# SiLU gates, B spread by TensorE and C products on GpSimd in a two-layer decoder kernel, with new instruction orders

## The chip, the cores and the metric

The kernel runs on all 8 cores of one Trainium2 chip, with no traffic between cores. The metric is the device time of one execution in microseconds, that of the slowest core, lower is better. Engines: PE is TensorE (products and transposes), DVE is VectorE, ACT is ScalarE, POOL is GpSimd, SP issues the DMAs.

## The reference

The input x is 4 sequences of 256 tokens, 256 wide; a context of 4 x 256 x 64 comes with it. Six steps follow, each `x = layernorm(x + step(x))`:

```python
# 1 selective scan: E = 512 channels, N = 16 states
hidden, gate = split(x @ W_in)                       # each E wide
hidden = silu(causal_conv4(hidden) + conv_bias)
dt, B, C = split(hidden @ W_x)                       # 128, N, N wide
dts = softplus(dt @ W_dt + b_dt)
state[e, n] = exp(dts[e] * A[e, n]) * state[e, n] + dts[e] * B[n] * hidden[e]   # over the tokens
y[e] = sum_n C[n] * state[e, n]
out = ((y + hidden * D) * silu(gate)) @ W_out
# 2 attention by the Gram matrix of the projected context, normalised scores, softmax
# 3 mixture of 8 experts, best 2, width 176, and a shared branch of width 352: silu(x Wg) * (x Wu) @ Wd
# 4 gated recurrence h = f * h + i, per channel, RMS-normalised, gated, projected
# 5 adjacency: scores of the context with itself, the best 76 of 256 per row kept, made symmetric, mixed in
# 6 mixture of 8 experts, best 2, width 128, and a shared branch of width 256
```

## The kernel before, in words

Each core owns 128 tokens. A sequence's second half needs the recurrences of its first half, so every core works on two units of 128 tokens: HIST (the tokens before its own; zeros and masked out by flags on cores that own a first half) and OWN. HIST goes through steps 1 to 3 and the recurrence of step 4; OWN goes through all six. Everything is float32, and the trace shows two passes of TensorE for each product.

**The scan.** Channels lie on partitions, in four tiles of 128; a scan step works on one state n of one unit, 128 x 512 values. Per state: ScalarE makes `dA = exp(dts * a)` into PSUM (four instructions, ring of 2 banks, L891); GpSimd makes `dbu = du * B[n]` (L548, ring of 4), with row B[n] copied to all partitions by a DMA through `b_dram` in four parts of four states; VectorE runs the scan (L1131) into a ring `st` of 4; TensorE transposes the state (L573) into one of two `h_bank`s. Then C[n], a value per token and so per partition after the transposes, is applied either by VectorE, which accumulates into `acc` (L1143, L1146; the states in `VEC_STATES`), or by ScalarE, which writes `hc` (L902; ring of 3), and TensorE adds it into `y_bank` with an identity product (L746). `JOIN` adds `y_bank` to `acc` on VectorE (L1151). For OWN, GpSimd also adds the state carried over from HIST to the first column (L553) and keeps the last columns of HIST (L528).

**Softplus.** `z = dt @ W_dt + b_dt` in a bank (L684 bias, L687 product); ScalarE takes Abs (L858), Exp of the negative (L860), Ln of one plus that (L863); VectorE adds max(z, 0) (L1076) and makes `du` (L1081).

**Feed-forward.** `Mlp` cuts the up products into five chunks (0, first layer, 352 columns) or three (1, second, 512 and 256). For each chunk: gate product G, Tanh of the halved gate on ScalarE (L819), `(tanh + 1) * gate` on VectorE (L1030), product U, weighting by router weights on VectorE (L1043), transposes T, down product D.

**Roots.** The inverse square roots of the norms are powers on GpSimd (L504), each behind a variance from VectorE.

**Top-k.** `adj` steps 2 to 11 for each half take MAX8 (L1090) and replace those values (L1093); they are independent of x and stand wherever the order puts them.

**Order.** Each engine runs one list, written out by hand as strings in `ORDER`: each letter takes the next step of one chain (p: HIST up to its scan, q: OWN up to its scan, g: gates, a: adjacency, s: scans, e: sums over states, 0 and 1: the layers of HIST and OWN). `BANK` names the PSUM bank of each product, `WARM` how many warm-up products on zeros TensorE makes ahead of a step (L584, L739). All waits are semaphores; an engine's list is run strictly in order. Input DMAs are issued by SP in the order of `loads`, in numbered parts with a semaphore each.

Of the kernel before, what the change touches and what calls it, by code (L numbers as in the profile page):

```python
# [34 lines left out]
KEEP_STEP = N - 4  # L35
B_PARTS = 4
# [50 lines left out]
VEC_STATES = {HIST: (1, 3, 5, 7, 9, 11, 13, 14, 15), OWN: (1, 4, 7, 10, 13, 14, 15)}  # L87
ACT_STATES = {g: [n for n in range(N) if n not in VEC_STATES[g]] for g in UNITS}

JOIN = {g: VEC_STATES[g][-2] for g in UNITS}  # L90
assert all(ACT_STATES[g][-1] < JOIN[g] for g in UNITS)


def chains():

    pre = [("hid", u, k) for u in UNITS for k in HID[u]] + [("conv", HIST, k) for k in HID[HIST]]
    pre += [("pre", HIST, k) for k in range(4)]
# [8 lines left out]
    def layer0(u):  # L106
# [12 lines left out]
        "ppppqaqppppqpqqssssassseesese0esseesgesaseesseseeassgs0asse00aease100e0ess0seaasee0es0eeaasa0ae00as0",  # L119
        "sseea0aes0aaqsaea0s0s00010110010110a0010a00a1111101ea11ae1111111111011a11p1100011a1111110e1111111111",  # L120
        "1111111",
    ],
    "dve": [
        "pppppspqqpepppssssesseeseaeqqsaseeqsqeseaessseeasesegesss0s0seese00s0s0s0eese00es0eses0s000sees0ees0",
        "eseg0e1aa0a010110a010a101010101aaa01a0a1101a1110a1a110111a111a011aaa1a10saaa1110010a1111111111111111",
        "1111111",
    ],
    "act": [
        "ppqpppqppsapqppqssqssesseeseeseseseaqseess0sseseesasgseasees0se00ss1ee0sa0seges00esa0eea0ses00ease0a",
        "s0e0ses0a00a00100110001ea1110010a100s11011111111a0a11111a1a1111100110011aa0a111a1111e111111a111a1a11",  # L130
        "1a11aae",
    ],
    "pool": [
        "saassesspsasaasass00sss1peaeesssseesspessaaespspsspaqsas00sp01g0seasss00e0000sss1000aa1e0pqa01e11100",
        "0a0ee01ae0eee11e0e0a1aea1p1a1qe1aee1q11a11e001e0q10e010110111a01pa0e111a11111111se1111e011e111e11111",
        "1ga010q",
    ],
}
BANK = [int(c) for c in "726105476252012111022002002230427647543721075475362030747641202502516227643761241"]
# [4 lines left out]
    ('G0_0', 0): 2,  # L144
    ('G0_0', 1): 1,
    ('T0_2', 0): 2,
    ('cT', 0): 10,
    ('cT', 1): 4,
    ('dt', 0): 3,
    ('hid0', 0): 17,  # L150
    ('hid1', 0): 3,
    ('scan', 0, 10): 2,
    ('scan', 0, 11): 2,
    ('scan', 0, 12): 5,
    ('scan', 0, 2): 1,
    ('scan', 0, 4): 3,
    ('scan', 1, 1): 1,
    ('scan', 1, 3): 4,
    ('scan', 1, 6): 2,
    ('sim', 0): 5,  # L160
    ('ss', 1): 7,
    ('x5T', 1): 14,
    ('z', 1): 1,
# [1151 lines left out]
```

## Time and profile before

| | us |
|---|---|
| median of 3 runs | 163.43 |
| lowest | 162.69 |
| profiled execution | 164.93 |
| its span on the slowest core, core 7 | 163.1 |
| spans of the other cores | 159.2 to 162.1 |

| engine | busy us of 163.1 |
|---|---|
| TensorE (matmul) | 147.1 |
| VectorE | 124.3 |
| ScalarE | 85.0 |
| GpSimd | 56.7 |

The busy time of TensorE holds the warm-up products, and matmul ends are modelled. The difference of 1.83 us between the execution and the span is what lies around the span.

### The profile page before, as it was taken

What the parts mean: (1) busy time and instruction counts of PE and PEld (TensorE: products, weight loads), DVE (VectorE), ACT (ScalarE), POOL (GpSimd) and SP (SyncE); (2) the same over time, 40 slices, a digit from 0 to 9 for tenths busy, and PEclk for the clock granted to TensorE, in tenths of its full rate; (3) what the DMA queues carried; (4) which work ended last, traced back from release to release, by engine and by line L of the source; (5) the groups of instructions that cost most, each with busy time, mean ns of one, the idle gap of its engine ahead of it and who ended that gap; (6) DMA issues with size and microseconds to landing.
All of it is one profiled execution on the core that took longest, in us unless ns stands there. A gap on an engine that the chain in (4) does not pass through costs nothing.

```text
span 163.1 us, 2547 instructions; the slowest of 8 cores (159.2 to 163.1 us)
## 1 busy us (share of the span) xinstructions
PE 147.1 (90%) x794; PEld 109.7 (67%) x794; DVE 124.3 (76%) x298; ACT 85.0 (52%) x228; POOL 56.7 (35%) x100
## 2 busy tenths in 40 slices
PE   7979999998989987879699999899999897699980
PEld 7968989864565675556356768676688797534860
DVE  0049135999999999999999999999999795526512
ACT  3036849999999999968683231223421321021400
POOL 1002139995898899749300011100200101200001
PEclk9999999999999999999999999999999999959999
DMA  2891088399999800000000899200000000000000
GB/s 65 172 314 41 26 141 287 67 220 252 306 317 371 322 8 0 0 0 2 2 0 6 249 296 301 118 0 0 6 0 0 0 4 0 0 0 0 0 0 32
DMA packets 8414, 16.02 MB, mean 98 GB/s; under 512 B 1009, under 2 KB 4945, under 8 KB 8018
## 3 DMA queue, kind: packets, MB, share of 16 engines
q1 hardware_dynamic: 8402, 15.87, 33.2%
q8 instruction: 6, 0.10, 0.3%
q14 instruction: 6, 0.05, 0.1%
HBM read 15.72 MB, written 0.15 MB: 97 GB/s over the span
## 4 chain that ended last, share of the span: by engine, by line
PE 41%; DVE 23%; issue 18%; POOL 9%; DMA 5%; SPq 1%; ACT 1%; DVEq 0%; POOLq 0%
PE work L602 9%; DVE scan_space L1131 7%; POOL scan_space L548 6%; PE h_bank L602 6%; DMA xT<-in_xT 5%; PE dA L602 5%; PE dA L643 4%; PE h_bank L573 3%; DVE bst L951 2%; PE h_bank L584 2%; PE y_bank L746 2%; DVE acc L1146 2%; PE work L584 1%; SPq L469 1%; PE y_bank L602 1%
## 5 line engine op out<-in xcount | busy, mean ns | idle before, releaser
L548 POOL TENSOR_TENSOR scan_space<-du,scan_space 128x512 f32<-128x512 f32 x32 | 40.5, 1269 | 6.9 <-DMA scan_space<-b_dram 6.3
L1131 DVE TENSOR_TENSOR_SCAN scan_space<-dA,scan_space 128x512 f32<-128x512 f32 x32 | 38.2, 1212 | 3.9 <-ACT dA L891 3.9
L891 ACT ACTIVATE dA<-dts,a_neg 128x127 f32<-128x127 f32 x128 | 38.9, 356 | 0.8 <-DVE scan_space L1131 0.6
L504 POOL TENSOR_TENSOR roots<-variances,mhalf 128x1 f32<-128x1 f32 x11 | 6.1, 553 | 67.1 <-DVE variances L964 60.1
L573 PEld LDWEIGHTS h_bank<-ident,scan_space 128*128 128x128 f32 x128 | 14.6, 141 | 10.2 <-issue 6.0
L573 PE MATMUL h_bank<-ident,scan_space 128*128 128x128 f32 x128 | 19.0, 276 | 1.3 <-DVE scan_space L1131 0.7
L746 PE MATMUL y_bank<-hc,ident 128*128 128x512 f32 x32 | 16.2, 593 | 0.0
L902 ACT ACTIVATE hc<-h_bank,c_cols 128x512 f32<-128x512 f32 x16 | 10.8, 672 | 0.0
L1146 DVE SCALAR_TENSOR_TENSOR acc<-h_bank,c_cols,acc 128x512 f32<-128x512 f32 x14 | 10.3, 733 | 0.0
L1060 DVE SCALAR_TENSOR_TENSOR cv<-y_bank,channel,cv 128x127 f32<-128x127 f32 (+2 forms) x6 | 1.6, 339 | 10.4 <-ACT cv L837 10.4
L584 PE MATMUL work<-warmth 128*128 128x128 f32 x72 | 9.3, 276 | 0.0
L584 PEld LDWEIGHTS work<-warmth 128*128 128x128 f32 x72 | 8.7, 192 | 0.3 <-issue 0.2
L584 PE MATMUL y_bank<-warmth 128*128 128x128 f32 x38 | 7.4, 377 | 1.0 <-POOL warmth L506 1.0
L584 PEld LDWEIGHTS y_bank<-warmth 128*128 128x128 f32 x38 | 7.2, 289 | 1.0 <-POOL warmth L506 1.0
L1090 DVE MAX8 m<-wk 128x8 f32<-128x256 f32 x18 | 7.5, 419 | 0.0
L796 ACT ACTIVATE h_t<-work 128x384 f32<-128x384 f32 (+2 forms) x7 | 3.3, 473 | 7.2 <-PE work L573 7.2
L739 PEld LDWEIGHTS h_bank<-warmth 128*128 128x128 f32 x40 | 5.3, 191 | 2.5 <-issue 1.3
L739 PE MATMUL h_bank<-warmth 128*128 128x128 f32 x40 | 6.0, 280 | 0.9 <-ACT hc L902 0.9
L602 PE MATMUL work<-wu,xsT 128*128 128x352 f32 x20 | 6.7, 459 | 0.0
L796 ACT ACTIVATE xsT<-work 128x256 f32<-128x256 f32 x4 | 1.5, 384 | 9.8 <-PE work L573 9.6
L1093 DVE MATCH_REPLACE8 wk<-m,wk 128x256 f32<-128x256 f32 x16 | 6.5, 409 | 0.0
L643 PE MATMUL work<-wd,h_t 128*128 128x256 f32 x28 | 6.5, 379 | 0.0
(285 smaller groups left out, 290.5 us busy)
## 6 DMA issues: line engine op xcount, KB each, us to landing
scan_space<-b_dram SPq DMA_DIRECT2D x8, 256.0 KB, 5.7
wu<-in_wu SPq DMA_DIRECT2D x5, 352.0 KB, 10.1
wd<-in_wd SPq DMA_DIRECT2D x4, 384.0 KB, 11.4
wg<-in_wg SPq DMA_DIRECT2D x4, 352.0 KB, 10.2
scan_space<-in_wg SPq DMA_DIRECT2D x1, 1280.0 KB, 8.3
scan_space<-in_wu SPq DMA_DIRECT2D x1, 1280.0 KB, 12.2
scan_space<-in_wd SPq DMA_DIRECT2D x1, 1280.0 KB, 15.0
w_in<-in_w_in SPq DMA_DIRECT2D x2, 256.0 KB, 5.2
```

The source lines that it names most:

```text
L548: gp.tensor_tensor(tile, du[:, u], b_rows[:, u, k:k + 1, :].to_broadcast([P, ET, P]), ALU.mult).then_inc(s["dbu_ready"], 1)
L573: return nc.tensor.transpose(dst, src, ident[:, :])
L584: mm(work[i][:, 0:P], warmth[:, :], warmth[:, :], start=True, stop=True)
L602: last = mm(t[:, col:col + width], lhs(c), rhs(c), start=(c == 0), stop=(c == depth - 1))
L643: last = mm(t[:, 0:H], h_t[lay][u][:, i, :], w[:, j, :], start=(i == 0), stop=(i == f.k_tiles - 1))
L739: mm(h_bank[i % H_BANKS][:, 0:P], warmth[:, :], warmth[:, :], start=True, stop=True)
L746: last = mm(y_bank[:, :], ident[:, :], hc[:, (hc_at[u, k] - 1) % HC_RING, :], start=False, stop=(k == ACT_STATES[u][-1]))
L891: last = A(dA[i % DA_RING][:, t, 1:P], dts[:, u, t, 1:P], ACT.Exp, scale=a_neg[:, t, k:k + 1])
L902: A(hc[:, (at - 1) % HC_RING, :], h_bank[(u * N + n) % H_BANKS][:, :], ACT.Copy, scale=c_cols[:, u, n:n + 1]).then_inc(s["hc_done"], 1)
L1090: kept[lt] = mark(V.max(out=m8[:, lt, :], in_=src[:, lt, :]))
L1131: V.tensor_tensor_scan(st[:, i % ST_RING].rearrange("p t l -> p (t l)"), dA[i % DA_RING].rearrange("p t l -> p (t l)"), dbu[:, i % DBU_RIN ...
L1146: V.scalar_tensor_tensor(out=acc[:, u], in0=h, scalar=cn, in1=acc[:, u], op0=ALU.mult, op1=ALU.add).then_inc(s["acc_done"], 1)
```

## The change

- **SiLU.** `SILU = {HIST: False, OWN: True}`. For OWN, in both feed-forwards, ScalarE applies Silu itself with the norm's root as scale and releases the bank; VectorE's `(tanh + 1) * gate` pass is gone, and the weights lose their factor of a half (`quad`, `half` are not made for OWN; `half_b` stays for the second router).
- **B by TensorE.** The first three states of HIST (`FRONT = 3`): TensorE spreads the rows of B over all partitions with a column of the identity, broadcast, as weights, into bank `bb`; VectorE makes their `dbu` from it. GpSimd starts at state 3; the DMA parts of B for HIST become (3,5), (5,8), (8,12), (12,16).
- **Softplus of HIST.** VectorE takes min(z, 20) in place of Abs; ScalarE takes Exp and Ln of that; VectorE takes the max of z and the result. OWN keeps the old form.
- **C on GpSimd.** For the OWN states 1, 4, 7, 10, 13 (`C_STATES`), GpSimd multiplies the state in `st` by row C[n], spread by a sixth DMA, in place; TensorE transposes and halves it straight into `y_bank` with `half_ident`. VectorE accumulates for HIST 1, 3, 5, 8, 11, 13, 14, 15 (before: 1, 3, 5, 7, 9, 11, 13, 14, 15) and OWN 3, 11, 14, 15 (before: 1, 4, 7, 10, 13, 14, 15).
- **Loads.** `channel` (convolution taps and biases, A, D) gets a part of its own, `CHAN`, ahead of the second half of the hidden columns of `w_in`.
- **Orders.** New `ORDER`, `BANK` and `WARM`. On VectorE, the first top-k round of each half comes into the scans of HIST, OWN's gate before most of OWN's scans, HIST's second weighting (U1) behind the last scan, U3 between `out` 4 and 5. On TensorE, `bb` ahead of z, HIST's G2 behind the last scan's transposes, HIST's last down product ahead of OWN's router product, the adjacency transposes ahead of the HIST projections of step 4. Warm-ups before x5T 17 instead of 14, before `ss` 9 instead of 7, before `hig` and `logit1` 1 instead of none; before `cT` of HIST none instead of 10, before `dt` of HIST none instead of 3.

```diff
+SOFTPLUS_LINEAR = 20.0
+SILU = {HIST: False, OWN: True}
+FRONT = 3
+B_CUTS = {HIST: (FRONT, FRONT + 2, 8, 12, N), OWN: (0, 4, 8, 12, N)}
...
-VEC_STATES = {HIST: (1, 3, 5, 7, 9, 11, 13, 14, 15), OWN: (1, 4, 7, 10, 13, 14, 15)}
+VEC_STATES = {HIST: (1, 3, 5, 8, 11, 13, 14, 15), OWN: (3, 11, 14, 15)}
+C_STATES = {HIST: (), OWN: (1, 4, 7, 10, 13)}
...
+                if stage == "sum" and k in C_STATES[u]:
+                    i = u * N + k
+                    if k == C_STATES[u][0]:
+                        pool.wait_ge(s["c_loaded"], 16)
+                    pool.wait_ge(s["scan_done"], i + 1)
+                    at = C_AT[u, k] - 1
+                    gp.tensor_tensor(st[:, i % ST_RING], st[:, i % ST_RING], c_rows[:, at:at + 1, :].to_broadcast([P, ET, P]),
+                                     ALU.mult).then_inc(s["hp_ready"], 1)
...
+                if stage == "bb" and k == 0:
+                    t = claim("bb", u)
+                    pe.wait_ge(loaded[IDENT], part_size[IDENT])
+                    pe.wait_ge(*read("bc", u))
+                    for n in range(FRONT):
+                        last = mm(t[:, n * P:(n + 1) * P], ident[0:2 * N, n:n + 1].to_broadcast([2 * N, P]),
+                                  b_t[:, u * P:(u + 1) * P], start=True, stop=True)
+                    fill(last, "bb", u)
...
+                if stage == "sum" and k in C_STATES[u]:
+                    pe.wait_ge(s["hp_ready"], C_AT[u, k])
+                    for e in range(ET):
+                        last = mm(y_bank[:, e * P:(e + 1) * P], st[:, (u * N + k) % ST_RING, e, :], half_ident[:, :], start=False,
+                                  stop=(k == last_y[u] and e == ET - 1))
+                    last.then_inc(s["hp_used"], 1)
...
+                    if SILU[u]:
+                        if c == 0:
+                            act.wait_ge(*root(*(("xat0", u, 3), ("hgrn", u, 6))[lay]))
+                        A(h_tok[lay][u][:, f.lo[c]:f.hi[c]], work_bank(f"G{lay}_{c}", u)[:, 0:f.hi[c] - f.lo[c]], ACT.Silu,
+                          scale=root_at(roots, *(("xat0", 3), ("hgrn", 6))[lay], u))\
+                            .then_inc(work_read[use[f"G{lay}_{c}", u][0]], 1)
+                        return
...
+                    dve.wait_ge(*full("z", u))
+                    V.tensor_scalar(za[:, u].rearrange("p t l -> p (t l)"), work_bank("z", u)[:, :], SOFTPLUS_LINEAR, None,
+                                    ALU.min).then_inc(s["z_limited"], 1)
...
+                    else:
+                        release(V.tensor_tensor(flat_dt, work_bank("z", u)[:, :], soft, ALU.max), "z", u)
...
+                if stage == "bb" and k > 0:
+                    dve.wait_ge(s["du_ready"], 1)
+                    dve.wait_ge(*full("bb", u))
+                    rows_b = work_bank("bb", u)[:, (k - 1) * P:k * P].unsqueeze(1).to_broadcast([P, ET, P])
+                    last = V.tensor_tensor(dbu[:, (k - 1) % DBU_RING], du[:, u], rows_b, ALU.mult)
```

## Rows read from the trace of the kernel before

**Rows 1.** List of cores: span and mean granted TensorE clock.

```profile
core 7: 163.1 us, clock 0.990
```

**Rows 2.** Timeline, core 7, up to the first scan: start, duration, idle before.

```profile
17.11 1.15 PE L684 MATMUL y_bank<-ones_row,b_dt 1*128 1x128 f32 x8
17.21 0.27 ACT L796 ACTIVATE b_t<-dA 32x128 f32<-32x128 f32 x1 [0.71 <-PE dA L602]
...
19.47 0.58 ACT L858 ACTIVATE za<-y_bank 128x512 f32<-128x512 f32 x1
...
22.14 0.69 DVE L1081 TENSOR_TENSOR du<-dts,hs 128x512 f32<-128x512 f32 x1
...
23.07 4.95 POOL L548 TENSOR_TENSOR scan_space<-du,scan_space 128x512 f32<-128x512 f32 x4 [6.28 <-DMA scan_space<-b_dram]
...
24.04 2.38 ACT L891 ACTIVATE dA<-dts,a_neg 128x127 f32<-128x127 f32 x8
```

**Rows 3.** Instructions of two lines: least, median, greatest ns, first and last start.

```profile
L1131 DVE TENSOR_TENSOR_SCAN scan_space<-dA,scan_space x32: 1194/1212/1225, 25.3 to 85.8; 128x512 f32<-128x512 f32 x32
...
L1188 DVE TENSOR_TENSOR es<-es x2: 153/519/885, 68.9 to 102.5; 128x1 f32<-128x1 f32 x2
```

**Rows 4.** Windows, core 7: length, busy PE, PEld, DVE, ACT, POOL, granted clock.

```profile
25.30:88.00 62.70, 57.01 (x310) 38.94 (x310) 60.56 (x87) 56.15 (x164) 46.36 (x72) 1.00 0.45 138
88.00:126.00 38.00, 37.45 (x168) 27.70 (x167) 36.10 (x122) 10.02 (x23) 3.11 (x6) 1.00 0.34 104
...
53.50:87.00 33.50, 29.14 (x145) 19.07 (x143) 32.86 (x58) 27.73 (x83) 21.02 (x32) 1.00 0.10 35
```

**Rows 5.** Window of the tail, core 7, TensorE alone: length, busy, granted clock.

```profile
142.40:147.00 4.60, 4.60 (x9) 0.63 0.00 0
```

**Rows 6.** Groups by form, core 7: busy us, mean ns, idle before.

```profile
L548 POOL TENSOR_TENSOR scan_space<-du,scan_space 128x512 f32<-128x512 f32 x32 | 40.5, 1269 | 6.9 <-DMA scan_space<-b_dram 6.3
...
L1146 DVE SCALAR_TENSOR_TENSOR acc<-h_bank,c_cols,acc 128x512 f32<-128x512 f32 x14 | 10.3, 733 | 0.0
L1090 DVE MAX8 m<-wk 128x8 f32<-128x256 f32 x18 | 7.5, 419 | 0.0
...
L1030 DVE SCALAR_TENSOR_TENSOR h_tok<-h_tok,work 128x352 f32<-128x352 f32 x3 | 1.5, 498 | 0.0
```

**Rows 7.** Timeline, core 7, where OWN's first feed-forward starts.

```profile
104.06 0.41 PE L573 MATMUL y_bank<-ident,row 128*128 128x128 f32 x2 [0.18 <-DVE row L968]
...
105.04 1.45 PE L602 MATMUL h_bank<-wg,xsT 128*128 128x360 f32 x4 [0.34 <-ACT xsT L796]
...
107.32 0.54 ACT L819 ACTIVATE h_tok<-h_bank,half 128x352 f32<-128x352 f32 x1
...
110.38 0.58 DVE L1043 SCALAR_TENSOR_TENSOR h_tok<-h_tok,quad,dA 128x352 f32<-128x352 f32 x1
```

**Rows 8.** Timeline of ScalarE, core 7, around the third table load.

```profile
49.99 1.28 ACT L842 ACT_TABLE_LOAD   x1
51.29 0.60 ACT L842 ACTIVATE sg<-work 128x512 f32<-128x512 f32 x1
```

**Rows 9.** Timeline, core 7, the tail.

```profile
137.00 3.29 PE L584 MATMUL work<-warmth 128*128 128x128 f32 x28
140.97 0.44 PE L573 MATMUL work<-ident,row 128*128 128x128 f32 x2 [0.69 <-DVE row L968]
...
142.41 3.02 PE L602 MATMUL y_bank<-scan_space,xsT 128*128 128x512 f32 x4
...
160.43 0.54 DVE L972 TENSOR_SCALAR row<-dA,mv,roots 128x256 f32<-128x256 f32 x1 [0.66 <-POOL roots L504]
```

**Rows 10.** Timeline, core 1, the same two places of the tail.

```profile
141.32 1.96 PE L602 MATMUL y_bank<-scan_space,xsT 128*128 128x512 f32 x4
...
157.64 0.54 DVE L972 TENSOR_SCALAR row<-dA,mv,roots 128x256 f32<-128x256 f32 x1 [0.66 <-POOL roots L504]
```

More of the change, by code:

```diff
@@ L137 @@
     ],
 }
-BANK = [int(c) for c in "726105476252012111022002002230427647543721075475362030747641202502516227643761241"]
+BANK = [int(c) for c in "1302647572012126021222122120246210640375627114156246106214363723505252752076470634"]
 WARM = {
[L144 to L152, printed above, removed]
+    ('att', 0): 2,
+    ('bb', 0): 2,
+    ('cT', 1): 5,
+    ('dt', 1): 1,
+    ('gram', 0): 2,
+    ('hid0', 0): 18,
+    ('hid1', 0): 4,
+    ('hig', 1): 1,
+    ('logit1', 1): 1,
+    ('scan', 0, 1): 2,
+    ('scan', 0, 10): 1,
@@ L153 @@
     ('scan', 0, 11): 2,
-    ('scan', 0, 12): 5,
+    ('scan', 0, 12): 1,
+    ('scan', 0, 15): 3,
+    ('scan', 0, 16): 2,
     ('scan', 0, 2): 1,
-    ('scan', 0, 4): 3,
-    ('scan', 1, 1): 1,
-    ('scan', 1, 3): 4,
     ('scan', 1, 6): 2,
[L160 to L163, printed above, removed]
+    ('scan', 1, 7): 2,
+    ('scan', 1, 9): 2,
+    ('sim', 0): 2,
+    ('ss', 1): 9,
+    ('x1T', 0): 1,
+    ('x5T', 1): 17,
+    ('yT', 0): 4,
 }
@@ L512, in _ @@
                 gp.memset(h_tok[0][u][:, F0.total:F0.k_tiles * P], 0.0)
+            pool.wait_ge(loaded[CHAN], part_size[CHAN])
             pool.wait_ge(loaded[IDENT], part_size[IDENT])
+            gp.tensor_scalar(half_ident[:, :], ident[:, :], 0.5, None, ALU.mult)
             for t in range(ET):
@@ L978, in ffn @@
                     rs = root_at(roots, "xat0", 3, u)
-                    V.tensor_scalar(quad[u][:, :], rs, rs, 0.5, ALU.mult, ALU.mult)
-                    V.tensor_scalar(half[u][:, :], rs, 0.5, None, ALU.mult).then_inc(su["half_ready"][u], 1)
+                    if not SILU[u]:
+                        V.tensor_scalar(quad[u][:, :], rs, rs, 0.5, ALU.mult, ALU.mult)
+                        V.tensor_scalar(half[u][:, :], rs, 0.5, None, ALU.mult).then_inc(su["half_ready"][u], 1)
                     dve.wait_ge(*full("G0_0", u))
@@ L1025, in ffn @@
                     release(normalize(work_bank(f.stage, u)[:, 0:H], f.stage, f.sum, rows_in + 1, u), f.stage, u)
+                elif k != 0 and k[0] == "G" and SILU[u]:
+                    pass
                 elif k != 0 and k[0] == "G":
@@ L1123, in _ @@
                         dve.wait_ge(s["dA_ready"], i + 1)
-                        dve.wait_ge(s["dbu_ready"], i + 1)
+                        if i == FRONT - 1:
+                            dve.wait_ge(*read("bb", HIST))
+                        elif i < FRONT:
+                            dve.wait_ge(s["front_ready"], i + 1)
+                        else:
+                            dve.wait_ge(s["dbu_ready"], i + 1 - FRONT)
                         if u == OWN:
@@ L1127, in _ @@
                         if i >= ST_RING:
-                            dve.wait_ge(s["h_full"], i - ST_RING + 1)
+                            before = divmod(i - ST_RING, N)
+                            if before in C_AT:
+                                dve.wait_ge(s["hp_used"], C_AT[before])
+                            else:
+                                dve.wait_ge(s["h_full"], turned_at[before])
                         if ST_RING <= i < N + ST_RING:
```

153 lines of the change are left out of this document (89 added, 64 removed).

## The prediction

> **What bounds the kernel now.** I read the list of cores first, then the windows by stage, the timeline at the joins, and the groups by form for prices. Core 7 is the slowest, 163.1 us [rows 1]; the profiled execution took 164.93 us, so 1.83 us lie around the span. Four stages have four limits.
>
> Up to the first scan a chain over all engines sets the time: step-size product z, softplus, du, then dA on ScalarE [rows 2]; the first scan starts at 25.3, the last at 85.8 [rows 3]. In the scans, 25.3 to 88, VectorE is busy 60.56 of 62.70 us, ScalarE 56.15, TensorE 57.01, GpSimd 46.36 [rows 4]: VectorE is the bound, with ScalarE close behind. From 88 to 126 TensorE is busy 37.45 of 38.00 and VectorE 36.10: TensorE is the bound, with 0.55 us free, and VectorE's top-k rounds fill the holes of a latency chain. From 126 a serial chain runs through the recurrence, and the last feed-forward is dense on TensorE, part of it at the low level of the clock on core 7 (granted 0.63 of 2.4 GHz on average in 142.4 to 147, a mixture of the two levels) [rows 5]. A gain on VectorE counts only in the second stage; on TensorE only in the third and the last.
>
> **Start: B by TensorE, min in softplus: +0.3 us.** Before, z's bias products start at 17.11, earlier than b_t is out of PSUM at 17.48 (17.21 + 0.27) [rows 2]. The new order puts the three row-spreading products of B ahead of z. They wait for b_t, then are six passes of a small contraction; the nearest row is the bias products, eight in 1.15, so 0.14 each and 0.8 in all. So z's own products start at 18.3, 1.2 late. ScalarE's Abs (0.58) becomes VectorE's min, nearest the accumulation that reads a 128x512 bank, 0.73 [rows 6]: +0.15, and I allow 0.05 for crossing engines. du was over at 22.83 (22.14 + 0.69) and is now over at 24.2. VectorE then makes two dbu tiles itself, 0.69 each as du, and the scan can go at 25.6: +0.3. Why not more: the old scan waited for dA, which ScalarE began at 24.04 behind evacuations for the other unit [rows 2]; these now lie inside z's longer chain. GpSimd's wait for the DMA of B (6.28, over at 23.07) goes, but dA was late, not dbu, so it pays nothing. The channel constants now load ahead of W_in's second half; on core 7 the later half of xT would still hold the own unit's convolution. Bounds -0.7 (the convolutions start earlier where the constants were last, and half of du's and dbu's chain hides) to +1.4 (z's and min's delay undiluted).
>
> **Scans: -0.6 us.** VectorE's work between first and last scan: sixteen accumulations become twelve, 4 x 0.73 = -2.9; the third dbu is made here, +0.7; two top-k rounds move in, each a MAX8 of 0.42 and a replace with its load of about as much, 0.85, so +1.7; the own gate moves ahead of the last scan and one weighting of two passes behind it, which cancel [rows 2, 6]. Net -0.5. VectorE idles 2.14 us in this stage [rows 4]; the moved round and dbu fill some of the first waits, but ScalarE now does two evacuations of about Abs's size between the first dA tiles and so delays the fourth scan: I take -0.7 for filled holes. Against it stand +0.6 for GpSimd. Its five new products, priced as its dbu at 1.27 [rows 6], are 6.35 us; in 53.5 to 87 it is busy 21.02 of 33.50 [rows 4], so they fit on average (27.4 of 33.5). ScalarE loses two scaled copies in the own unit and gains one in the history unit. TensorE drops five sets of transposes into h_bank and writes as many sets of products into y_bank. None of this is on the path as long as VectorE is. Bounds -3.5 (all 2.9 and part of the idle time) and +3 (GpSimd or a state slot late).
>
> What the rows show of GpSimd against VectorE: L1188, one column wide, takes 153 ns once and 885 once, and the long one, at 68.9, fell into the dbu products [rows 3]. The Trainium skill, "SBUF — State Buffer", section "Who interferes with whom", says that a VectorE operation with two SBUF inputs and a GpSimd operation that reads SBUF exclude each other for a whole instruction. By this rule, which this row agrees with, more GpSimd work lengthens such small steps; the scan reads dA from PSUM, and its 1212 ns stand.
>
> **From the last scan to the own unit's second transpose: +0.5 us.** The history unit's third gate product (nearest row 1.45, of 360 columns [rows 7]) stood before the last scan's transposes and now comes after, in a stage where TensorE has nothing free; and on VectorE a weighting comes between the statistics and the centred row. One or the other partly lies in holes: 0 to 1.45, I take 0.5.
>
> **After x2T: -0.5 us.** After these transposes (104.06, 0.41 long) TensorE came to the router and gate product at 105.04 only [rows 7]; the history unit's last down product now stands in that hole. All of 105.04 - 104.47 = 0.57 is covered; bounds 0 and -0.6.
>
> **Own feed-forward gates as SiLU: 0.** In the first layer five VectorE passes of 0.50 [rows 6] go, 2.5 us; in the second, three. But 104.5 to 126 is TensorE's, and in the last stage its products follow each other without waiting for the weightings: off the path, as for the two top-k rounds that went earlier. Bounds 0 and -0.6. What SiLU adds is a table load, once, after the own unit's router Exp: 1.28 [rows 8]. Tanh, Square and copies after it need no further one if the loaded set has them; if not, each is 1.28 more. It lies beside the small router steps of VectorE, which end where the weighting starts, at 110.38. The gate function started at 107.32 and takes 0.54 [rows 7]; with the load ahead it ends at 109.14, in time. Cover gone, it costs up to 1.28. The load at 49.99 ends at 51.27 and Tanh starts at 51.29 [rows 8]: nothing else is seen. The Trainium skill, "ScalarE: Activation LUTs", section "What ACT_TABLE_LOAD costs", gives 2.66 us for a switch, with a drain; by its figure the SiLU would end at 110.5 and the weighting be 0.1 late, behind TensorE still. The trace shows no such drain.
>
> **Tail: -1.7 us.** In core 7 the last feed-forward takes from 142.41 to the start of VectorE's last pass, 160.43, 18.02 us; in core 1 from 141.32 to 157.64, 16.32: the low clock costs 1.70 us [rows 9, 10]. Ahead of it 28 warm-up passes take 137.00 to 140.29, 0.118 each, and the transposes start at 140.97 [rows 9], a hole of 0.68 which three more pairs (0.70) close; one pair more goes into the hole before the router product, two more before the sum of squares. They end about when the input is there, so they delay nothing beyond 0.02. I expect full clock on every core: -1.7, bounds -1.7 and 0. The mirrored adjacency transposes move into a hole ahead of the history projections: 0.
>
> **Sum** for the profiled execution: +0.3 - 0.6 + 0.5 - 0.5 - 1.7 = -2.0, 164.93 to 162.9. The median, 163.43, lies 1.5 lower. Since the dip belongs to the tail of any late core, I take it to be in the median too: 163.43 - 2.0 = **161.4 us**.
>
> **Rivals.** (A) The forecast, 160.3 to 162.4: 0.47. (B) VectorE's relief is paid out: its net -0.5 and all 2.14 us of idle time come off the scans (in place of -0.6) and TensorE, with more done earlier, takes back the +0.5. That is -2.6 + 0.6 - 0.5 = -2.5: 158.9. For: TensorE has 5.7 us free there [rows 4]. Against: its block from 88 on cannot shrink. 0.24. (C) The clock dips all the same, since the holes around the sum of squares and the router stay: 161.4 + 1.7 = 163.1. 0.18. (D) Slower: GpSimd becomes the bound of the own unit's scans. Its queue is in order; a C product waits for its scan, and the next dbu product and the next root stand behind it, while a state's slot is free only when TensorE has used the product. It decides once waits eat the 6.1 us that GpSimd has over (33.5 - 27.4); then all five products, 6.35 us, lie on the path: 161.4 + 6.35 = 167.7. Against: dbu has four slots ahead. 0.07. (E) The exclusion as a mechanism here: each of the five products meets one two-input step of VectorE and holds it 0.73 (885 - 153), 3.7 at most, less the 0.6 in the sum: 164.5. They will not all meet one. 0.04.
>
> **Chances.** Two per cent is about what a measurement of this kernel can tell from no change: 160.16 to 166.70. Faster: B and a corner of A, 0.27. Slower: D, 0.07. Same: 0.66. The range 158.6 to 164.0 takes in A, C and most of B, leaves out D, E and B's best end; A's own is 160.3 to 162.4.
>
> **What would show it.** First scan on the slowest core at 25.6, with z and min later, not dbu. From first to last scan start 60 us instead of 60.5, no wait of a scan on GpSimd above 1 us. From x2T of the own unit to the end of that feed-forward unchanged within 0.6. One more table load of 1.28, with no wait of TensorE behind it. Granted clock 1.0 through the last feed-forward, 16.3 us long, on all cores. I am wrong if the scan stage moves by more than 2 us or the clock still dips.

## The result and the profile after

The changed kernel took 165.95 us in the median of 20 executions, the kernel before 163.39 us on the same chips. The plain medians stand 1.6% apart. The ratio is 1.0116, 95% interval 1.0082 to 1.0149: slower, where 161.4 and a gain were forecast; it leaves out eight executions of the changed kernel, 167.2 to 167.6 us, which lie more than 1.5% above its fastest. The slowest core of these eight spans 165.4 or 165.5 at a mean clock of 0.962.

The profiled execution took 165.83 us. List of cores of the changed kernel, span and mean granted clock (the kind of row in [rows 1]):

```profile
core 0: 161.0 us, clock 0.987
core 1: 164.0 us, clock 0.977
core 2: 162.0 us, clock 0.989
...
core 6: 160.0 us, clock 0.995
```

The spans come in steps, and the steps go with stretches of TensorE's lower clock level, called falls below. From the page of its slowest core, core 1, the granted clock in 40 slices:

```profile
PEclk9999967799999999999999999999999999999999
```

The fall that the kernel before had in the last feed-forward [rows 5] is gone, and there is a new one where it had none, in the sixth to eighth slice (20.5 to 32.8 us). Windows of the start on core 1 (us, PE busy, granted clock, DMA share, GB/s):

```profile
16.00:20.00 4.00, 4.00 (x31) 1.00 0.14 38
20.00:24.00 4.00, 4.00 (x21) 0.57 0.94 229
24.00:28.00 4.00, 4.00 (x25) 0.86 0.45 155
28.00:32.00 4.00, 4.00 (x23) 0.71 0.72 230
```

TensorE was busy throughout, before the fall too. By slices of 1 us the clock is at 0.50, the 1.2 GHz level, in 21 to 23 and in 27 to 30. Cores 1 and 4 had this; cores 0, 2, 3 and 5 had another such fall at 73 to 79; cores 6 and 7 had none.

Distances between marks, in us (hs of HIST is the start of ScalarE's Silu for hidden; x2T's row is the centred row that TensorE transposes ahead of a unit's first feed-forward; the end is the start of VectorE's last pass). Before is core 1, which had no fall before the end; after are a core of each kind:

| | before, core 1 | after, core 0 | after, core 2 | after, core 1 |
|---|---|---|---|---|
| hs to first scan | 11.02 | 11.12 | 11.12 | 11.92 |
| first to last scan | 60.52 | 60.83 | 62.42 | 63.20 |
| last scan to x2T's row | 17.62 | 18.49 | 18.54 | 18.48 |
| from there to the norm of the first feed-forward | 24.96 | 24.12 | 24.12 | 24.12 |
| to the first gate product of the last | 14.02 | 14.02 | 14.02 | 14.02 |
| to the end | 16.32 (18.02 on cores 0, 4, 5 and 7) | 16.32 | 16.32 | 16.32 |

Core 0's fall comes at 75 to 79, when HIST's first gate product is nearly done, and costs it nothing. So where the clock stays up at the places that matter, the change costs 0.1 in the start and 0.3 in the scans, nothing more in sum up to the last feed-forward, and gives back the 1.7 of the tail; where it falls in the start it costs 3.2 more (0.8 up to the first scan and 2.4 in the scans), where it falls before the gate product 1.6. A core with both would span about 165.5, as the slowest cores of the eight executions left out do. No profile of the changed kernel shows such a core, but e9 below does: its core 0 has hs + 11.91 and 64.8 in the scans. So 1.0116 is the smaller figure of what the change costs.

How the low clock gets from TensorE to the scans is read on ScalarE. Timeline of ScalarE, core 1, changed kernel:

```profile
21.98 0.28 ACT L850 ACTIVATE dt<-work 128x128 f32<-128x128 f32 x1 [0.22 <-PE work L639]
23.75 0.27 ACT L850 ACTIVATE b_t<-work 32x128 f32<-32x128 f32 x1 [1.49 <-PE work L639]
23.92 1.22 ACT L956 ACTIVATE dA<-dts,a_neg 128x127 f32<-128x127 f32 x4
25.45 0.60 ACT L850 ACTIVATE sim<-work 128x512 f32<-128x512 f32 x1 [0.31 <-PE work L750]
25.94 1.23 ACT L956 ACTIVATE dA<-dts,a_neg 128x127 f32<-128x127 f32 x4
28.12 0.60 ACT L921 ACTIVATE za<-work 128x512 f32<-128x512 f32 x1 [0.95 <-PE work L733]
```

Between the first dA tiles stand evacuations of other products: dt and bc of OWN, sim, z of OWN, kv. dA is ready to go at 22.5 (du starts at 22.45), but stands behind bc, whose product with dt's took 3.65 us at the low clock and 2.05 on core 0. VectorE on the same core shows the price, scan by scan:

```profile
25.18 1.22 DVE L1223 TENSOR_TENSOR_SCAN scan_space<-dA,scan_space 128x512 f32<-128x512 f32 x1 [0.72 <-ACT dA L956]
27.20 1.22 DVE L1223 TENSOR_TENSOR_SCAN scan_space<-dA,scan_space 128x512 f32<-128x512 f32 x1 [0.80 <-ACT dA L956]
...
30.54 1.22 DVE L1223 TENSOR_TENSOR_SCAN scan_space<-dA,scan_space 128x512 f32<-128x512 f32 x1 [0.68 <-ACT dA L956]
32.70 1.22 DVE L1223 TENSOR_TENSOR_SCAN scan_space<-dA,scan_space 128x512 f32<-128x512 f32 x1 [0.94 <-ACT dA L956]
34.95 2.39 DVE L1223 TENSOR_TENSOR_SCAN scan_space<-dA,scan_space 128x512 f32<-128x512 f32 x2 [0.38 <-ACT dA L956]
```

3.5 us of waits, against 0.5 on core 0. In the kernel before, dt and bc of OWN stood ahead of dA too, but dA then came in pairs with only z of OWN between them.

The second place is VectorE's own list. TensorE on core 2, before HIST's router and gate product:

```profile
72.19 0.41 PE L610 MATMUL work<-ident,row 128*128 128x128 f32 x2 [1.15 <-DVE row L1033]
73.16 2.47 PE L639 MATMUL work<-wg,xsT 128*128 128x360 f32 x4 [0.57 <-ACT xsT L850]
```

It idles 1.15 and 0.57, the clock is at its lower level right after, and the gate product takes 2.47 instead of 1.45 [rows 7]. VectorE's rmx waits for that product and the next scan stands behind rmx: 1.22 us idle there on core 2, 0.42 on core 0. This wait is 0.80 of the 1.6 us that core 2 loses to core 0. The other 0.77 is the small step behind it, which took 0.22 on core 0. VectorE and GpSimd, core 2:

```profile
75.87 0.99 DVE L1050 TENSOR_TENSOR rnmx<-rmx,roots 128x1 f32<-128x1 f32 x1
75.58 1.27 POOL L576 TENSOR_TENSOR scan_space<-du,scan_space 128x512 f32<-128x512 f32 x1
```

Both end within 0.01 us of each other. So a delay of VectorE here also changes which of its small steps meet a GpSimd product.

Two such small steps of VectorE on core 0, and the row of the tail:

```profile
69.69 1.21 DVE L1279 TENSOR_TENSOR er<-es,roots 128x1 f32<-128x1 f32 x1
...
79.45 0.93 DVE L1060 TENSOR_TENSOR wf<-sc,rest 128x8 f32<-128x8 f32 x1
...
158.30 0.54 DVE L1037 TENSOR_SCALAR row<-dA,mv,roots 128x256 f32<-128x256 f32 x1 [0.67 <-POOL roots L529]
```

One-column and eight-column steps last 1.21 and 0.93, where the same lines outside the scans take 0.16 and 0.17. L1279 too ends with a GpSimd product (69.61, 1.28 long). The last row answers to [rows 10]: 16.32 after the first gate product at 141.98, on every core.

### The profile page after: what moved, and what is told of

Its sections match the earlier page's. It is cut to its first block, busy times and chain, and to the rows that moved or that the text cites. A ratio compares the mean times of both kernels' runs of the same rounds, so it can differ in the third digit from the quotient of the medians.

```text
span 164.0 us, 2574 instructions; the slowest of 8 cores (159.8 to 164.0 us)
## 1 busy us (share of the span) xinstructions
PE 150.2 (92%) x814; PEld 114.3 (70%) x814; DVE 121.4 (74%) x287; ACT 85.4 (52%) x227; POOL 60.2 (37%) x103
## 4 chain that ended last, share of the span: by engine, by line
PE 46%; DVE 19%; issue 15%; POOL 15%; ACT 2%; POOLq 1%; DVEq 0%; ACTq 0%
POOL scan_space L576 10%; PE work L639 7%; PE work L621 6%; PE h_bank L639 6%; DVE scan_space L1223 6%; PE dA L639 4%; PE y_bank L680 4%; PE h_bank L680 4%; PE h_bank L621 2%; PE work L610 2%; PE h_bank L610 2%; POOL scan_space L589 2%; DVE h_tok L1110 1%; DVE bst L1016 1%; PE y_bank L800 1%
## 5 line engine op out<-in xcount | busy, mean ns | idle before, releaser
L576 POOL TENSOR_TENSOR scan_space<-du,scan_space 128x512 f32<-128x512 f32 x29 | 36.9, 1274 | 9.6 <-DMA scan_space<-b_dram 8.3
L529 POOL TENSOR_TENSOR roots<-variances,mhalf 128x1 f32<-128x1 f32 x11 | 6.1, 556 | 60.7 <-DVE variances L1029 52.0
L621 PE MATMUL work<-warmth 128*128 128x128 f32 x70 | 13.1, 353 | 1.0 <-POOL warmth L531 1.0
L1127 DVE SCALAR_TENSOR_TENSOR cv<-work,channel,cv 128x128 f32<-128x128 f32 (+3 forms) x18 | 4.8, 340 | 9.8 <-ACT cv L899 9.8
L850 ACT ACTIVATE h_t<-work 128x384 f32<-128x384 f32 (+1 forms) x8 | 3.7, 463 | 7.9 <-PE work L610 7.9
L639 PE MATMUL work<-wg,xsT 128*128 128x352 f32 (+1 forms) x20 | 6.9, 468 | 0.6 <-ACT xsT L850 0.6
L589 POOL TENSOR_TENSOR scan_space<-scan_space,c_rows 128x512 f32<-128x512 f32 x5 | 6.4, 1276 | 1.2 <-DVE scan_space L1223 1.2
L639 PE MATMUL h_bank<-wu,xsT 128*128 128x352 f32 x20 | 6.7, 459 | 0.0
L800 PEld LDWEIGHTS y_bank<-hc,ident 128*128 128x128 f32 x30 | 4.9, 190 | 2.4 <-ACT hc L967 1.2
L680 PE MATMUL y_bank<-wd,h_t 128*128 128x256 f32 x28 | 6.5, 379 | 0.0
L680 PE MATMUL h_bank<-wd,h_t 128*128 128x256 f32 x28 | 6.4, 379 | 0.0
## 6 DMA issues: line engine op xcount, KB each, us to landing
scan_space<-in_wu SPq DMA_DIRECT2D x1, 1280.0 KB, 11.7
```

The costliest lines, as they stand in the source:

```text
L576: gp.tensor_tensor(tile, du[:, u], b_rows[:, u, k:k + 1, :].to_broadcast([P, ET, P]), ALU.mult).then_inc(s["dbu_ready"], 1)
L589: gp.tensor_tensor(st[:, i % ST_RING], st[:, i % ST_RING], c_rows[:, at:at + 1, :].to_broadcast([P, ET, P]), ALU.mult).then_inc(s["hp_read ...
L621: mm(work[i][:, 0:P], warmth[:, :], warmth[:, :], start=True, stop=True)
L639: last = mm(t[:, col:col + width], lhs(c), rhs(c), start=(c == 0), stop=(c == depth - 1))
L680: last = mm(t[:, 0:H], h_t[lay][u][:, i, :], w[:, j, :], start=(i == 0), stop=(i == f.k_tiles - 1))
L800: last = mm(y_bank[:, :], ident[:, :], hc[:, (hc_at[u, k] - 1) % HC_RING, :], start=False, stop=(k == last_y[u]))
```

## The experiments

Seventeen kernels were run. Ratios are to the kernel before, in the same session, with 95% intervals; for e6 there is none. The expectations name four theories: T1, the low clock costs the time; T2, the C products on GpSimd do; T3, B by TensorE makes the start late; T4, VectorE and ScalarE wait in line for TensorE at two places, and so pass on each of its delays.

| run | median us | ratio |
|---|---|---|
| e1 start warm-ups back | 166.44 | 1.0195 [1.0159, 1.0231] |
| e2 before + tail warm-ups | 162.51 | 0.9927 [0.9892, 0.9962] |
| e3 hole filled | 166.12 | 1.020 [1.012, 1.028] |
| e4 e1 and e3 | 167.47 | 1.0260 [1.0232, 1.0288] |
| e5 scans first in the lists | 169.43 | 1.0343 [1.0291, 1.0394] |
| e6 e5 with warm-ups | 169.17 | none |
| e7 C products one column | 165.16 | 1.0070 [1.0038, 1.0102] |
| e8 no B by TensorE | 164.37 | 1.0026 [0.9992, 1.0060] |
| e9 tanh gates, first layer | 167.67 | 1.0145 [1.0048, 1.0242] |
| e10 before, colder start | 163.00 | 0.9947 [0.9919, 0.9975] |
| e11 e8, two pairs more in the tail | 163.24 | 0.9981 [0.9950, 1.0011] |
| e12 z ahead of B | 165.04 | 1.0089 [1.0054, 1.0125] |
| g1 e10 and the tail | 161.94 | 0.9883 [0.9832, 0.9934] |
| g2 e11, hole filled exactly | 162.55 | 0.9918 [0.9881, 0.9956] |
| g3 B over all 128 rows | 164.61 | 1.0036 [1.0004, 1.0068] |
| g4 B behind dt and bc of OWN | 165.50 | 1.0088 [1.0046, 1.0130] |
| g5 whole change, clock kept | 163.30 | 0.9987 [0.9959, 1.0015] |

### Warm-ups put back (e1), in the tail alone (e2), in the hole (e3), both (e4)

```diff
+    ('cT', 0): 10,
+    ('dt', 0): 3,
-    ('sim', 0): 2,
+    ('sim', 0): 5,
```

> The changed kernel with the warm-up pairs that it had dropped ahead of the first scan put back (cT of HIST 10, dt of HIST 3, sim 5 instead of 2). Theory T1 (the clock falls at the start of some cores because these went): no granted clock under 0.9 between 20 and 32 us on any core, last scan at about 85.4 instead of 88.4 on cores 1 and 4, slowest core 162.0 instead of 164.0 to 165.5, execution about 163.5 to 164. Theory T2 (the C products on GpSimd, which hold VectorE's small steps and a slot of the state ring, cost the time): unchanged within 0.5 of 165.9. Theory T3 (B by TensorE ahead of z makes the start late): first scan still at 25.2 on cores 1 and 4 and the time at least the changed kernel's, since 30 warm-up passes stand in the start besides.

> The kernel before, with nothing of the change but its warm-ups in the last stages (x5T 17 instead of 14, ss 9 instead of 7, one ahead of logit1 and hig). T1: full clock in the last feed-forward on all cores, which then takes 16.32 instead of 18.02 on the late ones: 163.4 - 1.7 = 161.7. Rival: the dip in the tail moves with the later history of the engine and these pairs do nothing in the old order: 163.4.

e3 adds `('x2T', 0): 8, ('G0_0', 0): 4` to the changed kernel; e4 adds both sets.

> The changed kernel with 8 pairs ahead of HIST's x2T and 4 ahead of its router and gate product, which fill the idle 1.15 and 0.57 us of TensorE before 73.2. T1: no granted clock under 0.9 in 72 to 80 on any core; cores 2 and 3 go from 162.0 to about 160.3, first to last scan start 60.8 instead of 62.4; the cores with the early dip keep 164.0, so the execution is 165.5 to 166. Rival (GpSimd's C product is what waits in these stages): 62.4 stays with the clock full.

> The changed kernel with both sets of warm-ups. T1: all cores between 160 and 161.5, first to last scan start 60.8 on all, execution about 162 to 162.5, that is 3.5 to 4 below the changed kernel and about 1 below the kernel before. T2: within 0.5 of 165.9. T3: no lower than 164.5.

e1 did what it should to the clock, full from 20 to 32 on all eight cores of the profiled execution, although the products of B over few rows were still there, and yet the kernel became slower. Every core now had the first scan at hs + 12.55 and 62.3 or more to the last. VectorE, core 1 of e1, full clock:

```profile
25.83 1.22 DVE L1225 TENSOR_TENSOR_SCAN scan_space<-dA,scan_space 128x512 f32<-128x512 f32 x1 [1.35 <-ACT dA L958]
28.53 1.22 DVE L1225 TENSOR_TENSOR_SCAN scan_space<-dA,scan_space 128x512 f32<-128x512 f32 x1 [1.48 <-ACT dA L958]
```

The twenty passes stand ahead of dt and bc of OWN on TensorE, their evacuations ahead of dA on ScalarE. e3 likewise: in the profiled execution the clock was full on all cores up to 160, and 62.4 from first to last scan on all, because its 16 and 8 passes (1.95 and 1.16 us) outlasted the holes and the gate product began at 75.22 on core 0 instead of 73.88; rmx waited 1.47 us there. So the low clock was a cause, but the lists pass on any delay of TensorE at these two places. e4 paid both, 167.47: hs + 12.55, and 63.9 in the scans at full clock. e2 gave the tail by itself: 16.31 for the last feed-forward on all cores, 1.0 us (0.7%) in the execution, less than the 1.7 of a core that had the fall: once that core is faster, another is the slowest.

### Scans first (e5, e6)

The order of the steps, written out in words (`pre.O.1` is dt and bc of OWN, `adj.0.1` sim, `ffn0.H.1` HIST's router step):

```diff
 act:  ... pre.O.1 | scan.H.0 | adj.0.1 | scan.H.1 | pre.O.2 | scan.H.2
 ->    ... scan.H.0 | scan.H.1 | pre.O.1 | adj.0.1 | scan.H.2 | pre.O.2
 dve:  ffn0.H.1 | scan.O.11   ->   scan.O.11 | ffn0.H.1
```

> The changed kernel with two swaps in its lists and nothing else: on ScalarE the first two dA tiles come ahead of the evacuations of dt, bc and sim (which wait for TensorE), and on VectorE the scan of state 11 of OWN comes ahead of HIST's router step (which waits for TensorE's first gate product). Theory T4 (what the runs before this one point to: in the new order VectorE and ScalarE wait in line for TensorE products at two places, so each delay of TensorE there, by the clock or by warm-ups, is paid once more by the scans): no scan waits above 0.3 us in 24 to 33 even where the clock is low, first scan at hs + 11.1 on every core, 60.8 or less from first to last scan start on all cores, execution 162 to 163. T1 as first put (the low clock itself): the cores with the dip keep 163.5 to 164 and the execution stays at 165.5 to 166.

> The same two swaps with the start's warm-ups put back (cT of HIST 10, dt of HIST 3, sim 5) and a few in the hole (x2T of HIST 4, its router and gate product 2). T4: the clock stays full and the warm-ups no longer delay a scan, so 61 from first to last scan on all cores, execution 162 to 162.5. If the warm-ups delay something else (z of OWN, the first transposes), 163 to 164.5.

Refuted as a cure: the slowest version of all. TensorE's z of OWN needs dt evacuated, which now came two dA tiles later; TensorE idled 1.45, its clock fell somewhere in 19 to 35 on every core (on cores 3 and 4 twice), and the evacuation of kv, still ahead of the fourth dA, came at 31. ScalarE, core 0 of e5:

```profile
27.95 0.60 ACT L921 ACTIVATE za<-work 128x512 f32<-128x512 f32 x1 [1.00 <-PE work L733]
28.58 0.63 ACT L925 ACTIVATE za<-za 128x512 f32<-128x512 f32 x1
31.03 0.47 ACT L850 ACTIVATE kv<-h_bank,context 64x256 f32<-64x256 f32 x1 [1.81 <-PE h_bank L759]
31.40 1.23 ACT L956 ACTIVATE dA<-dts,a_neg 128x127 f32<-128x127 f32 x4
```

The waits were moved from four scans to one of 3.30. The second swap did no better: from HIST's x2T row to the row ahead of OWN's first transposes (x1T) it took 25.2 us on core 0, at full clock there, against 23.7 in the changed kernel. e6, with full clock on every core up to 151, still took 65.3 from first to last scan. The coupling of the lists is confirmed, the remedy was not one.

### C products one column wide (e7)

```diff
-                    gp.tensor_tensor(st[:, i % ST_RING], st[:, i % ST_RING], c_rows[:, at:at + 1, :].to_broadcast([P, ET, P]),
+                    gp.tensor_tensor(st[:, i % ST_RING, :, 0], st[:, i % ST_RING, :, 0],
+                                     c_rows[:, at:at + 1, 0].to_broadcast([P, ET]),
```

C of the five states is left unapplied in all other columns.

> The changed kernel with GpSimd's five C products cut to one column of 128 (4 values a row instead of 512): C is left unapplied in the rest, all waits stay. T2 (GpSimd's time and its exclusion of VectorE cost): the small VectorE steps stretched to 0.9 to 1.2 us fall back to 0.15, so 1.5 to 2 us off the undisturbed cores' scans (60.8 to about 59), execution 164 to 164.5. T4: the same at most 0.5, and the cores with a dip stay 3 us late: 165.5.

With GpSimd's 6.4 us gone, first to last scan takes 60.2 instead of 60.8, on all eight cores. That is what the C products cost VectorE on a core whose clock stays up: 0.6 us, a third of what T2 asked for. In this profiled execution no core had a fall at the start or at 73; in seven of the ten executions the slowest core spanned 163.3 to 163.9 at a mean clock of 0.979, which fits the changed kernel's core with the fall at the start (164.0, 0.977) less these 0.6. That is inferred from the sizes. Why no execution had the 165.5 of both falls is open.

### Without B by TensorE (e8, e11), z ahead of it (e12), behind dt and bc (g4), over all rows (g3)

> The changed kernel with no B by TensorE: the first three dbu come from GpSimd over the DMA again, TensorE's six passes with a contraction of 32 and two warm-up pairs go from ahead of z. T3 (bb ahead of z makes the start late and its few-row passes bring the clock down): z and softplus 1.5 us earlier, then the scan waits for dA or the DMA; first scan at hs + 10.5 to 11.1 and fewer cores with a dip at 20 to 30, execution 163 to 164. T4: first scan at most 0.2 earlier, since dA is behind dt and bc on ScalarE; the dips stay; 165 to 166.

> The changed kernel with z ahead of the products of B instead of behind them (ScalarE's evacuation of qk comes ahead of a_neg as well). T3 (bb ahead of z makes the start late): first scan at hs + 10.2 instead of 11.1, execution 1 us below the changed kernel. T4: dts is 1.2 earlier, but dA waits in ScalarE's list for dt and bc of OWN, so the first scan comes at most 0.3 earlier; early dips as in the changed kernel, 165.5 to 166.

> The changed kernel with z first, then dt and bc of OWN, and only then the products of B, and 3 pairs ahead of the last router. T4 (ScalarE's first dA stands behind the evacuations of dt and bc, so their products must come early): dA begins at hs + 8.4 instead of 9.2, and the first scan goes when the spread rows are there, hs + 9.8 to 10.2 instead of 11.1, execution 162.5 to 164, by whether the clock dips. If the first scan stays at 11, what was late is something else.

```diff
-        b_t = sb("b_t", [2 * N, L])
+        b_t = sb("b_t", [P, L])              # rows 32 to 127 are zero
-  last = mm(t[:, n * P:(n + 1) * P], ident[0:2 * N, n:n + 1].to_broadcast([2 * N, P]),
+  last = mm(t[:, n * P:(n + 1) * P], ident[:, n:n + 1].to_broadcast([P, P]),
```

> The changed kernel with the six passes that spread B contracting over all 128 rows (96 of them zeros) instead of 32; same number of passes, same order. If the few rows of these products bring the clock down at the start: no low clock in 18 to 31 on any core, slowest core 162.5, execution 164 to 164.4. If it is the time they take from the list (z, dt and bc later, and what falls between them): dips as in the changed kernel, 165.5 to 166.

e8 had no low clock at the start on any core and was 0.9% faster than the changed kernel (1.0026 against 1.0116), although its first three dbu came over the DMA again (the first scan of core 0 waited 2.40 us for GpSimd; it came at hs + 10.5 to 11.4). g3 keeps the passes and their time and changes only their rows, apart from a clearing of `b_t` on GpSimd that ScalarE waits for at the very start. TensorE, core 0 of g3, and the windows beside it:

```profile
17.25 0.88 PE L722 MATMUL h_bank<-b_t,ident 128*128 128x128 f32 x6
18.05 1.15 PE L731 MATMUL y_bank<-ones_row,b_dt 1*128 1x128 f32 x8
```

```profile
20.00:24.00 4.00, 4.00 (x29) 1.00 0.69 189
24.00:28.00 4.00, 4.00 (x31) 1.00 0.79 211
28.00:32.00 4.00, 3.82 (x29) 1.00 0.42 99
```

The same six passes at the same place, as long as before (0.88; in the changed kernel 0.93), but over 128 rows: clock full in 18 to 31 on all eight cores, and in ten executions no span above 163.0, where the changed kernel had 163.9 or more in 15 of 20. Marks are otherwise those of the changed kernel: hs + 11.16, and 60.8 in the scans, or 62.4 on four of the five cores with a fall at 74 to 79. On core 2, one of the four, rmx waited only 0.35 longer than on the changed kernel's core 0; the rest of its 1.6 us went into small steps beside GpSimd products (L1057 at 1.12, L1062 at 1.26). So the price of this fall does not go by the length of the delay. z first (e12) brought the start forward to hs + 10.94 and left a fall at the start on one core in eight, but the scans took 61.6 at best; g4 put dA at hs + 8.3 and the first scan at hs + 10.8, but one core still fell (25 to 28) and first to last scan took 61.8 at best. Both brought less than T3 and T4 expected.

e8 had a new fall, late in the last feed-forward of all cores, to a level of its own:

```profile
148.00:149.00 1.00, 1.00 (x6) 0.89 0.00 0
149.00:150.00 1.00, 1.00 (x6) 0.81 0.00 0
```

It stayed at 0.81 to the end, neither of the two levels of TensorE's own gate, with TensorE busy throughout; the feed-forward took 17.8 to 18.1 on the eight cores. The Trainium skill, "TensorE: Matmul & The Clock Gate", section "Seeing it yourself", tells of a third state of 13/16 that takes a whole die soon after a third core on it starts dense matmuls. The level agrees (0.81); the extent only partly: in e6 it was on cores 4 to 7, which are one die, in e7 on cores 0, 1, 6 and 7 and not on 2 to 5, and in e5 on the same four as in e7.

> The changed kernel without B by TensorE, and 3 pairs instead of 1 ahead of the last router product. The run without B lost 1.55 us of its gain in the last feed-forward, where the granted clock was 0.81 from 148.5 on. If the small hole ahead of the router brings that: the last feed-forward takes 16.35 on all cores and the time is 162.9. If not: 164.4 again, and the fall hangs on something earlier.

Two pairs more ahead of the last router, and 16.3 on all cores of the profiled execution, 163.24: as expected. But the changed kernel and g3 had one pair there and no such level in their profiled executions, so that these pairs keep it away is not shown.

### The old kernel with a colder start (e10), and with the tail (g1)

> The kernel before without its warm-ups ahead of cT (10 pairs) and dt (3) of HIST and with 2 instead of 5 ahead of sim, the amounts of the changed kernel. If the missing warm-ups bring the clock down at the start whatever the order: granted clock at its low level in 18 to 30 on some cores, 165 to 166. If it is the products of B with few rows, or the new order, that do it: clock full there, and the first scan up to 1 us earlier since 20 passes go from ahead of dt of OWN: 162.5 to 163.4.

> The kernel before, without the warm-ups ahead of cT and dt of HIST (sim 2), and with the new ones of the tail (x5T 17, ss 9, hig 1, logit1 3); nothing else of the change. The two effects measured alone (0.995 and 0.993) should add: full clock in the start, 16.32 for the last feed-forward, slowest core 159 to 159.5, execution 161 to 161.5, ratio 0.985. If they don't add (the dip moves elsewhere): 162.5 or more.

e10 refutes the first form of T1 for the old order. The old order keeps its clock up to 138 on every core without the warm-ups ahead of cT and dt, and is faster: 59.5 from first to last scan on all cores instead of 60.5. Its new limit is the one that B by TensorE was to remove. VectorE, core 0 of e10:

```profile
19.74 0.69 DVE L1079 TENSOR_TENSOR du<-dts,hs 128x512 f32<-128x512 f32 x1
21.95 4.99 DVE L1129 TENSOR_TENSOR_SCAN scan_space<-dA,scan_space 128x512 f32<-128x512 f32 x4 [1.52 <-POOL scan_space L546]
```

hs + 10.07 on cores 0, 2 and 7, but 11.7 to 12.25 on cores 3 to 5. What is late there is the DMA, as GpSimd on core 4 of e10 shows:

```profile
23.23 4.94 POOL L546 TENSOR_TENSOR scan_space<-du,scan_space 128x512 f32<-128x512 f32 x4 [7.10 <-DMA scan_space<-b_dram]
```

g1 adds the tail: 161.94, 1.2% faster than the kernel before and the best of all. The two gains (0.5% and 0.7%) add. It differs from the kernel before in seven warm-up counts alone: four raised, two dropped, one lowered.

### The hole filled exactly (g2), the whole change with its clock kept (g5), tanh gates (e9)

```diff
 g2 = e11 + ('x2T', 0): 5
 g5 = g3  + ('x2T', 0): 5, ('logit1', 1): 3
```

> The changed kernel without B by TensorE, with 3 pairs ahead of the last router, and 5 ahead of HIST's x2T, whose 10 passes (1.2 us) just fill the hole of 1.15. If the hole brings the dip at 72 to 77 and the fill costs nothing: 60.2 from first to last scan on all cores (before this: 60.2 or 62.2) and 162.4. If the passes delay the gate product and with it VectorE's list: 61 or more on all, 163.5.

> The whole change as it stands, with only its three clock falls taken away: the spreading of B contracts over 128 rows, 5 pairs ahead of HIST's x2T, 3 ahead of the last router. If the clock is all that stood between the forecast and the measurement: first scan at hs + 11.15, 60.8 from first to last scan, 42.6, 14.0 and 16.3 after it on every core, spans up to 161.6, execution 163.4 at most on late cores and 162.9 in the median, ratio 0.995. If more than 164 is measured, the change costs something besides.

TensorE, core 1 of g2:

```profile
70.80 1.28 PE L621 MATMUL work<-warmth 128*128 128x128 f32 x10
72.04 0.44 PE L610 MATMUL work<-ident,row 128*128 128x128 f32 x2
73.04 1.45 PE L639 MATMUL work<-wg,xsT 128*128 128x360 f32 x4 [0.56 <-ACT xsT L850]
```

The ten passes end when the row comes, the gate product takes 1.45, and the scans 60.1 to 60.7 on all cores. Whether warm-ups pay is a matter of tenths: e3's eight and four pairs cost 1.5 where five cost nothing. g5 does the same in the changed kernel itself; its list of cores:

```profile
core 0: 161.1 us, clock 0.996
core 1: 160.3 us, clock 0.994
...
core 6: 161.5 us, clock 0.997
```

No low level on any core before 158, 163.30 us: 2.65 below the changed kernel, 1.3% by the ratios. So the two falls are the slowdown, and the whole change with its clock kept is no faster than the kernel before. The kernel before had its own fall in the tail, though. Against e2, the old order with its tail kept at full clock, g5 is 0.6% slower (0.9987 against 0.9927), and against g1 1.0%: at full clock on both sides the change is a small loss.

> The changed kernel with the own unit's gates of the first feed-forward as before (Tanh on ScalarE, five VectorE passes of 0.50); the second keeps SiLU. The forecast's term of 0 for SiLU: within 0.3 us of the changed kernel, stage from the last scan to the last normalisation of this layer still 42.6. Rival (VectorE's relief paid there): 1 to 2.5 us slower.

The ratio's interval overlaps the changed kernel's, but the stage is clear: from x2T's row to the norm 25.15 with Tanh and VectorE's passes (core 3, which had no fall), 24.12 with SiLU. TensorE and VectorE on core 3 of e9, at the end of the feed-forward:

```profile
125.11 0.38 PE L610 MATMUL y_bank<-ident,row 128*128 128x128 f32 x2
126.31 0.63 PE L610 MATMUL work<-ident,wk 128*128 128x128 f32 x4 [0.82 <-DVE wk L1192]
...
126.08 0.48 DVE L1086 SCALAR_TENSOR_TENSOR h_bank<-row,roots,h_bank 128x256 f32<-128x256 f32 x1
```

Its down products are over at about 125.1, but VectorE is still at the adjacency mask and adds the row at 126.08 only, back to back behind it. In the changed kernel (core 0) the two nearly meet (125.72 and 125.93); in the kernel before (core 1) VectorE was the later by 0.36 (124.92 and 125.28). SiLU in the first layer is worth 1.0 us in this order of steps.

## Why the prediction was wrong, step by step

**Start, +0.3.** The size was about right where the clock held: +0.1 from hs, du 1.4 late as forecast (over at 23.14 on core 1, before 21.74). But the step priced B by TensorE only by its 0.8 us and never asked what these passes and the dropped warm-ups do to the clock in a stage that had been at full clock. This is the step that failed, worth 3.2 us on the cores that set the time. The fall needs both. Without the products over few rows it stays away (g3, e8), with the warm-ups put back too (e1), and in the old order the dropped warm-ups alone do not bring it (e10).

**Scans, -0.6.** Measured +0.3 on a core without a fall that matters, so 0.9 off. From first to last scan VectorE is busy 58.96 of 60.83 us on core 0, before 58.40 of 60.52 on core 1: +0.56 where -0.5 and +0.6 for GpSimd made +0.1. The C products cost 0.6 as forecast (e7). In e7 the small steps beside GpSimd are still some 0.4 longer in sum than before (L1061 at 1.26 and L1059 at 1.10 among them), which the forecast had not counted. Of the 0.7 taken for filled holes 0.25 came: a wait of 1.20 for dA is gone, but new ones of 0.18 and 0.30 for dA and 0.42 at rmx stand in its place. Beyond that comes the second fall of the clock, 1.6 us on cores 2 and 3, through rmx ahead of a scan: a wait of VectorE for TensorE, and small steps that then meet GpSimd, in a stage that the forecast called VectorE's.

**Last scan to x2T, +0.5; after x2T, -0.5.** Measured +0.87 and -0.84. The sum held; the reason for the second held only in part, so the size is partly luck. It was put down to HIST's down product in a hole of TensorE, and **SiLU at 0**. TensorE's down products did end 0.7 earlier, 21.88 after x2T's row instead of 22.58; but e9 shows 1.03 from SiLU, without which this stage would be 0.2 longer than before. The forecast said that this stage is TensorE's and VectorE's relief off the path, from busy times of 37.45 and 36.10 of 38.00 [rows 4]. TensorE is the denser, but VectorE's list, with the top-k rounds in it, ended last: with two engines 1.4 us apart in 38, the end of the stage has to be looked at, not the sum. The table load took its 1.28 (108.35 on core 0), Silu began right behind it at 109.64, and the first weighting had 0.31 to wait, TensorE nothing.

**Tail, -1.7.** Right on the cores that had the fall, and full clock on all cores. In the execution it gave 1.0 to 1.2 (e2). The forecast took the full 1.7 over to the median because it put the fall on late cores; but cores 0 and 4 of the kernel before, the two that start first (hs at 11.84 and 11.70), had it as well, and when the slowest core loses 1.7 another takes its place.

**Sum.** 163.4 + 0.1 + 0.3 - 1.1 = 162.7 with the clock kept; g5 measured 163.3, and the 0.6 between is not explained. With 3.2 for the fall on the slowest core 162.7 becomes 165.9, and 165.95 was measured. That agreement is in part luck: the 0.6 is missing from it, and the median mixes executions with slowest spans from 162.0 to 165.5.

**Rivals.** None was it. D (GpSimd as the bound) did not come: GpSimd's waits stayed off the path and the products cost 0.6. E had the right kind of row (L1279 at 1.21) and a sixth of its price; it also makes up a good part of the second fall's 1.6. C looked for the clock in the tail, the only place where the kernel before had shown a fall; no rival priced a fall where the clock had been full.

## What to carry to other kernels

Treat TensorE's granted clock as a state that every edit of its list can change, in stages where it has been full too: after an edit look at the clock of every core before looking at anything else, and be wary of products over few rows. A warm-up or an evacuation costs what stands behind it in the in-order lists of the other engines; a fill must end when the input comes, and then it is free. A delay of one engine can also change which of another's small steps meet GpSimd. Measure each warm-up by leaving it out: two sets of the old kernel and a part of a third cost 0.5% and protected nothing there.

## What the runs showed of the hardware

- Six passes over 32 rows in place of 128, of the same length (0.93 and 0.88 us), were followed by 1.2 GHz on some cores within 4 us, and over 128 rows on none of eight. With the warm-ups of HIST's dt, of cT and of sim put back around them (e1) the 32 rows brought no fall either.
- Identical programs on the eight cores of one execution fell on some cores and not on others (at 20, at 27, at 73 or never), so the slowest core carries the worst case; which core it is changes from execution to execution.
- A third granted level of 0.81 appeared in the last 10 to 15 us of dense products, on all cores of e8 and on four of those of e5, of e6 and of e7. What keeps it away in the other runs is open.
- One-column steps of VectorE (L1279, L1050) took 1.21 and 0.99 us beside a GpSimd product of 1.27 and ended with it, 0.16 and 0.22 elsewhere.
- Which cores of an execution fall, and why some executions of a kernel fall less than others, was not found.
